# Cross attention on one core: inverse softmax sums go to all partitions through memory instead of through TensorE

### What is the reference?

```python
q = _rope(_rms_norm(q, q_norm_w), draft_position_ids)
k = _rope(_rms_norm(k, k_norm_w), full_position_ids)
k, v = jnp.repeat(k, N_REP, axis=1), jnp.repeat(v, N_REP, axis=1)
scores = jnp.einsum('bhqd,bhkd->bhqk', q, k) * SCALE
probs = jax.nn.softmax(scores, axis=-1)
attn = jnp.einsum('bhqk,bhkd->bhqd', probs, v)
```

### Which lines change?

Instead of four transposes and a copy, ScalarE stores the inverse sums of a step to memory after the first exponential of the next step, waits later in that step for the store, and loads them with one DMA that repeats the same 448 numbers on all 128 partitions. The multiplication of the output moves on VectorE from before the third maximum of the step to its end, just ahead of the reciprocal. The very last step keeps the old way. The tile of inverses now has two buffers and the order query, head. New events tie the parts together, and the turning of keys no longer waits for the copy of the inverse sums.

```diff
--- before.py
+++ after.py
@@ -2176,7 +2176,7 @@
...
-def cross_attention(nc, ahead_of, ctxT, xT_hi, xT_lo, tables, qT_src, q_scales, oT, next_w):
+def cross_attention(nc, inv_sums, ahead_of, ctxT, xT_hi, xT_lo, tables, qT_src, q_scales, oT, next_w):
...
@@ -2201,7 +2201,7 @@
...
         inv = [sb(f"inv{i}", [S, HQ]) for i in range(2)]
-        inv_all = sb("inv_all", [P, HQ, S])
+        inv_all = [sb(f"inv_all{i}", [P, S * HQ]) for i in range(2)]
         pT_hi = sb("pT_hi", [P, 4, HQ, S], F32R)
@@ -2243,8 +2243,10 @@
...
         inverted = ev("inverted", 4)
-        inv_turned = ev("inverse_turned", 4)
-        inv_kept = ev("inverse_kept", 4, 1)
+        inv_put = [ev(f"inverse_stored{i}", 2, step=16) for i in range(2)]
+        inv_in = [ev(f"inverse_spread{i}", 2, step=16) for i in range(2)]
+        last_turned, last_kept = ctx.sem("last_inverse_turned"), ctx.sem("last_inverse_kept")
+        act_ticks = ctx.sem("act_ticks")
         p_turned = ev("p_turned", N, 2)
@@ -2462,8 +2464,6 @@
...
                 wait(pe, kT_ready, b, i - 1)
-                if not (isinstance(b, int) and b == 0) and not (isinstance(b, int) and b == 1 and i == 0):
-                    wait(pe, inv_kept, b - 1, i - 1)
                 for j in range(KVH):
@@ -2485,15 +2485,13 @@
...
-            def turn_inv(b, i):
-
-
-                wait(pe, inverted, b, i)
-                wait(pe, inv_kept, b, i - 1)
-                wait(pe, kT_ready, *((b + 1, i) if not (isinstance(b, int) and b == B - 1) else (b, 3)))
+            def turn_last_inverse():
+
+                wait(pe, inverted, B - 1, 3)
+                wait(pe, kT_ready, B - 1, 3)
                 for j in range(HQ):
-                    mm = pe.transpose(ps_r[:, j * S:(j + 1) * S], inv[i % 2][:, j:j + 1].broadcast_to((S, P)), ident[0:S, 0:S])
-                mm.then_inc(inv_turned.sem, 1)
+                    mm = pe.transpose(ps_r[:, j * S:(j + 1) * S], inv[1][:, j:j + 1].broadcast_to((S, P)), ident[0:S, 0:S])
+                mm.then_inc(last_turned, 1)
...
@@ -2524,7 +2522,6 @@
...
                     pb, pi = before(b, i)
-                    turn_inv(pb, pi)
                     weigh(pb, pi, par if i else 1 - par)
@@ -2539,7 +2536,7 @@
...
             batches(pe, start, step)
-            turn_inv(B - 1, 3)
+            turn_last_inverse()
             weigh(B - 1, 3, 1)
@@ -2593,10 +2590,25 @@
...
-            def keep_inv(b, i):
-                wait(act, inv_turned, b, i)
-                wait(act, o_ready, b, i - 1)
-                act.activation(inv_all[:, :, :], ps_r[:, 0:HQ * S].rearrange("p (h q) -> p h q", h=HQ), ACT.Copy).then_inc(inv_kept.sem, 1)
+            def store_inverse(b, i):
+                wait(act, inverted, b, i)
+                carry(act, b, act_ticks)
+                act.dma_start(inv_sums[b, i], inv[i % 2][:, :]).then_inc(inv_put[i % 2].sem, 16)
+
+            def spread_inverse(b, i):
+                wait(act, inv_put[i % 2], b, i // 2)
+                carry(act, b, act_ticks)
+                if not isinstance(b, int) or b or i > 1:
+                    wait(act, o_ready, b, i - 2)
+                    carry(act, b, act_ticks)
+                every = inv_sums[b, i].rearrange("s h -> (s h)").unsqueeze(0).broadcast_to((P, S * HQ))
+                act.dma_start(inv_all[i % 2][:, :], every).then_inc(inv_in[i % 2].sem, 16)
+
+            def keep_last_inverse():
+                act.wait_ge(last_turned, 1)
+                wait(act, o_ready, B - 1, 1)
+                act.activation(inv_all[1][:, :].rearrange("p (q h) -> p h q", h=HQ),
+                               ps_r[:, 0:HQ * S].rearrange("p (h q) -> p h q", h=HQ), ACT.Copy).then_inc(last_kept, 1)
...
@@ -2616,15 +2628,17 @@
...
                 exp(b, i, 0, par)
+                if begun(b, i):
+                    store_inverse(*before(b, i))
                 exp(b, i, 1, par)
...
                     keep_v(nb, i, npar)
-                if begun(b, i):
-                    keep_inv(*before(b, i))
                 if more or i < 3:
                     high_q(*after(b, i))
+                if begun(b, i):
+                    spread_inverse(*before(b, i))
                 copy_pT(b, i, 0)
@@ -2637,7 +2651,6 @@
...
             k_sq.open(act)
-            inv_kept.open(act)
             act.sem_inc(c_hi_ready.sem, 1)
@@ -2646,7 +2659,7 @@
...
             batches(act, start, step, lambda: high_q(0, 0))
-            keep_inv(B - 1, 3)
+            keep_last_inverse()
             for c in range(NQ):
@@ -2713,14 +2726,18 @@
...
                 if not isinstance(b, int) or b or i > 1:
-                    wait(dve, inv_turned, b, i - 2)
+                    wait(dve, inv_put[i % 2], b, i // 2 - 1)
                 dve.reciprocal(inv[i % 2][:, :], total[:, :]).then_inc(inverted.sem, 1)
...
                 wait(dve, o_put[i % 2], b, i // 2 - 1)
-                wait(dve, inv_kept, b, i)
-                dve.tensor_tensor(ov[i % 2][:, :, :], ps_o[:, :, :], inv_all[:, :, :], ALU.mult).then_inc(o_ready.sem, 1)
+                if isinstance(b, int) and (b, i) == (B - 1, 3):
+                    dve.wait_ge(last_kept, 1)
+                else:
+                    wait(dve, inv_in[i % 2], b, i // 2)
+                dve.tensor_tensor(ov[i % 2][:, :, :], ps_o[:, :, :],
+                                  inv_all[i % 2][:, :].rearrange("p (q h) -> p h q", h=HQ), ALU.mult).then_inc(o_ready.sem, 1)
...
@@ -2741,12 +2758,12 @@
...
                     low_v(b + 1, i, 1 - par)
-                if begun(b, i):
-                    scale_o(pb, pi)
                 maximum(b, h, i, 2, par)
...
                 low_p(b, i, 1)
+                if begun(b, i):
+                    scale_o(pb, pi)
                 invert(b, i)
@@ -3122,6 +3139,7 @@
...
     x1 = dram("x1", (T, D))
+    inv_sums = dram("cross_inverse_sums", (B, KVH, S, HQ))
     rows_n = dram("x2_normed", (T + P, D))
@@ -3158,7 +3176,7 @@
...
     cross_out_w = CrossOutputWeights(nc, xwoT, o2T, beside)
-    ca = cross_attention(nc, cross_w, ctxT, *x1T, tables, qT, q_scales, o2T, cross_out_w)
+    ca = cross_attention(nc, inv_sums, cross_w, ctxT, *x1T, tables, qT, q_scales, o2T, cross_out_w)
     clear(nc, out_w, out1, cross_w, ca)
```

### What did one profiled run look like?

One profiled execution on the slowest core, in us unless ns is written; L12 is line 12 of the kernel. 1 busy time (PEld: TensorE's weight loads), 2 busy tenths in 40 slices (PEclk: granted clock), 3 DMA queues, 4 the chain that ended last, 5 costly groups with the idle time before them and its releaser, 6 DMA issues. The chain is left out here.

```text
span 2242.2 us, 37439 instructions
## 1 busy us (share of the span) xinstructions
PE 2103.8 (94%) x10873; PEld 1697.3 (76%) x10874; DVE 1416.5 (63%) x3266; ACT 948.3 (42%) x2030; POOL 860.3 (38%) x974
## 2 busy tenths in 40 slices
PE   6899999996899998699999999999999789959997
PEld 5788888884777777588888888888888678854443
DVE  6455555566888888477777777776777646553332
ACT  4233333334333333355665656565656522213332
POOL 5100000001666666545434443434334145644453
PEclk9999999997999999899999999999999999979999
DMA  7212121136344445342222222222221156435554
GB/s 237 79 59 71 55 75 56 56 109 204 119 146 147 150 144 172 105 129 65 66 74 81 65 64 74 76 64 64 72 64 34 52 192 192 137 109 96 128 92 66
DMA packets 290716, 226.32 MB, mean 101 GB/s; under 512 B 150162, under 2 KB 257282, under 8 KB 288322
## 3 DMA queue, kind: packets, MB, share of 16 engines
q1 hardware_dynamic: 276898, 190.46, 29.0%
q0 software_dynamic: 8736, 18.39, 4.7%
q10 hardware_dynamic: 4992, 16.37, 2.2%
HBM read 136.63 MB, written 88.53 MB: 100 GB/s over the span
## 5 line engine op out<-in xcount | busy, mean ns | idle before, releaser
L2586 ACT ACTIVATE ca_prob<-ca_ps_s,ca_down,ca_scales 112x487 f32<-112x487 f32 x256 | 193.9, 757 | 243.5 <-DVE ca_down L2711 243.5
L2400 POOL TENSOR_TENSOR ca_k<-ca_k 125x512 f32<-125x512 f32 x64 | 82.7, 1292 | 334.2 <-DVE ca_k L2674 334.2
L2707 DVE TENSOR_REDUCE ca_top<-ca_ps_s 112x1 f32<-112x487 f32 x256 | 168.5, 658 | 42.4 <-PE ca_ps_s L77 42.4
L650 POOL COPY sa_val<-lat_v 112x128 f32<-112x128 f32 (+1 forms) x64 | 19.4, 304 | 417.3 <-PE sa_ps_o L709 417.0
L2701 DVE TENSOR_TENSOR ca_pT_lo<-ca_ps_t,ca_pT_hi 125x448 fp32r<-125x448 f32 x256 | 152.8, 617 | 3.0 <-ACT ca_pT_hi L2594 3.0
L2485 PEld LDWEIGHTS ca_ps_t<-ca_ident,ca_prob 112*125 112x125 f32 x1024 | 132.2, 189 | 19.1 <-ACT ca_prob L2586 11.3
L2594 ACT ACTIVATE ca_pT_hi<-ca_ps_t 125x448 fp32r<-125x448 f32 x256 | 125.6, 545 | 48.3 <-PE ca_ps_t L2485 48.2
L2485 PE MATMUL ca_ps_t<-ca_ident,ca_prob 112*125 112x112 f32 x1024 | 133.7, 273 | 8.5 <-ACT ca_prob L2586 8.5
L2943 PE MATMUL ffn_ps_g<-expert_raw,ffn_xT 128*128 x280 | 133.6, 600 | 0.8 <-issue 0.8
L75 PE MATMUL sa_ps_q<-x0T_hi,qf_hi 128*128 128x448 f32 (+1 forms) x256 | 111.0, 434 | 6.4 <-DMA sa_xl<-x0T_lo 6.4
L75 PE MATMUL out_ps_y<-out_early_w_hi,out_early_o_hi 128*128 128x512 f32 x224 | 93.9, 419 | 23.4 <-DVE out_early_o_lo L1406 15.3
(11 more groups left out here) (336 smaller groups left out, 6385.9 us busy)
## 6 DMA issues: line engine op xcount, KB each, us to landing
self_outT<-sa_ov SPq DMA_DIRECT2D x64, 224.0 KB, 2.4
out_early_o_raw<-self_outT SPq DMA_DIRECT2D x56, 256.0 KB, 2.9
cross_qT<-out_qt SPq DMA_DIRECT2D x56, 256.0 KB
ca_q_raw<-cross_qT SPq DMA_DIRECT2D x64, 224.0 KB, 2.8
cross_outT<-ca_ov SPq DMA_DIRECT2D x64, 224.0 KB, 3.0
out_o_raw<-cross_outT SPq DMA_DIRECT2D x52, 256.0 KB, 3.7
expert_raw<-in_expert_w SPq DMA_DIRECT2D x8, 1536.0 KB, 7.0
ca_c_first<-in_ctxT SPq DMA_DIRECT2D x15, 750.0 KB, 5.1
```

The lines of the kernel that those rows point to most:

```text
L2400: pool.tensor_tensor(k1[0:m, :], k1[0:m, :], k2[0:m, :], ALU.add).then_inc(k_added.sem, 1)
L2586: act.activation(prob[j % 2][:, 0:KV], ps_s[j % 2][:, 0:KV], ACT.Exp, bias=down[:, j:j + 1], scale=scales[par][:, n:n + 1], accum_out=tota ...
L2707: dve.tensor_reduce(top[:, j:j + 1], ps_s[j % 2][:, 0:KV], AX.X, ALU.max, negate=True).then_inc(topped.sem, 1)
```

### How long did it take before?

| what | before |
|---|---|
| time, median of 3 runs | 2243.07 us |
| the three runs' own times | 2242.14, 2243.07, 2245.0 us |
| span of the profiled execution | 2242.2 us |
| TensorE busy in the span | 2103.8 us (94%) |
| VectorE, ScalarE, GpSimd busy | 1416.5, 948.3, 860.3 us |
| copies of the inverse sums (L2599) | 64, median 542 ns, starting from 970.6 to 1787.1 us |

### Faster or slower?

The edit saved 1.0% of the run time.

The changed kernel takes 2219.97 us, the median of four runs (2218.22 to 2221.9); the kernel before took 2242.61 us beside it (2240.39 to 2245.0). The ratio is 0.9898, with a 95% interval of 0.9887 to 0.991: 22.6 us, or 1.0%, faster.

What follows compares the result with a forecast made beforehand. The prediction took TensorE to set the pace where the change acts, except in the last batch. From 2243 us it took 25 for the transposes and gave back 4 at the end: 2222 us, between 2214 and 2238.

Steps and rivals of the forecast that it cites:

- The main term: TensorE, cross attention: four transposes and the slower product behind them leave 63 steps, 0.40 us each, 25 us saved.
- the changeover: TensorE, first weighing product after the transposes: lasts 0.45 us where the next lasts 0.37, put down to switching from transposes.
- The last sequence: Last batch, TensorE busy 77.98 of 87 us: no projections hide store and load, some 4 us given back.
- TensorE's clock: TensorE's granted clock: taken as full from 1300 to 1400 us; the sum has no term for it.
- The round trip in time: Store and spreading load: load lands in 2.8 us, near 1212.8, one microsecond ahead of the output's multiplication near 1214.
- The strongest way to the other side: Store and load 3 us later every step delay ScalarE and VectorE: 0.6 us more than saved, near 2260; slower 0.10.

### Why was the prediction right, and where its steps missed?

**The cause.** The kernel is faster because TensorE, which is busy for all of 100 us in the middle of the cross attention, no longer does four small transposes in 63 steps. The profile shows 0.40 us less a step. With four transposes of no use put back in 60 steps of the changed kernel, and the rest of the change left in place, it took 2241.35 us, where the kernel before took 2241.2; with one transpose instead of four in the old kernel it took 2224.81 us. With the later multiplication alone in the old kernel nothing changed (2241.48 us).

**The main term.** The prediction took 0.40 us a step for the transposes, from the start of one group to the start of the next and from the slower product behind it, 25 us in all. Pairs of sequences became 105.79 - 102.59 = 3.20 us shorter for eight steps, 0.40 us a step: the term is right in size. Its division was less so. It put 0.32 us down to the four transposes and 0.08 to the changeover; taking away three of them saved 0.28 us a step, 0.09 each, which leaves 0.12 us for the fourth and the changeover together.

**The last sequence.** The prediction gave back 4 us there, on the ground that TensorE has idle time and that no projections hide the round trip (the store to memory and the load from it). Some of the gain was lost, but less. From the start of the last sequence but one to the last exponential the stage became only 1.4 us shorter, where eight steps of 0.40 would have made 3.2; so some 1.8 us were given back. This is the term that was mis-sized.

The round trip is not needed for such a loss. With one transpose instead of four in the old kernel there is no round trip, and the same stretch became 0.84 us shorter, where a pair of sequences in the middle became 2.25 us shorter: 1.4 us were lost there too. In the changed kernel the trace shows one wait for the load in this stretch, of 0.33 us. With the useless transposes put back in the first five of these eight steps it took 89.74 us there, 1.97 us more than without them, 0.39 us for each; so the slots of these five steps are worth as much as in the middle. The last three steps had no transposes even so, and yet the stretch was 0.5 us longer than before (89.21 us).

The rows name a candidate that the prediction put at nothing, TensorE's clock. Its mean in this stretch was 0.96 of the full one before and 0.94 after, with two drops to 1.2 GHz before and three after; with one transpose it was also 0.94, with three drops, and with the later multiplication alone, where the stretch took the 89.21 us of before, 0.96 with two drops. Of 88 us, 0.02 is 1.8 us of TensorE's time at the full clock (an estimate from these rows). No run tried the clock or the round trip there by itself, so the cause of this loss stays open.

With 1.8 in place of 4 the sum of the forecast, 2243 - 25 + 4 = 2222, would be 2220 us; measured were 2219.97. That the two meet so closely is chance: the four runs lie 3.7 us apart.

**The round trip in time.** The prediction had the data ready one microsecond ahead of the multiplication. The numbers behind that missed, in opposite ways. It counted with a step of 12.96 us, the mean over the whole stage; in the middle a step took 105.79 / 8 = 13.22 us. The load lands in 3.3 us and not 2.8. But ScalarE's queue issues it before the copy of the next queries runs, at 1199.42 in a step whose copy began at 1199.79, and not after the copy's end. The multiplication of that step came at 1205.03, so the data were there some 2.3 us ahead.

**The strongest way to the other side.** The prediction saw it in a round trip that is late in every step, at 0.6 us a step more than is saved, and near 2260 us. That sum is wrong by its own words: 63 steps of 0.6 are 38 us on top of the 2243 of before, some 2281; 2260 is 38 us on top of the forecast. It did not come about. The store was late in 5 of 63 steps (4.4 us at most, 1.7 in the median), ScalarE then stood for 2.0 to 2.3 us, where in the same step of other sequences it stood for 1.5 to 2.0 us anyway, and the multiplication waited 2.3 us in all over the run. The sequences with such a step were no longer than the others, 51.20 to 51.38 us, since TensorE did not have to wait: between 1005 and 1700 us it waited 0.3 us in all.

**What was not foreseen.** The sums now lie by query and then head, and the multiplication reads every fourth one: it took 948 ns and not the 625 of before (medians). Reading in order brought it to 614 ns and left the sequences as long as they were. On the path of the end this would have been 20 us in 63 steps; beside a TensorE that is busy all the time it cost nothing that shows.

### What carries over to other kernels?

Where one engine is busy without a gap, count what leaves it from start to start of its neighbours in the timeline, not by the duration of an instruction: the four transposes are 0.26 us long each in the trace and cost 0.10 each, with the changeover counted in. Work moved from that engine to a DMA round trip cost nothing that shows here in the middle of the stage, where the data mostly landed before its reader's turn, and where it came late in a few steps TensorE did not wait. So look for the reader's slack in the step, and look apart at the stretch where the busy engine has gaps: there a saved slot need not shorten the step. A new layout for a spread operand should be read in the reader's order too, for the engine that bears it today may be the limit tomorrow.

### What did the runs show of the hardware?

A VectorE multiplication of 128 x 448 numbers whose SBUF operand is read with a step of four 32-bit elements took 948 ns, and 614 ns with the operand read in order. ScalarE's copy into the same layout, once in the last step, took 972 ns, and 545 ns when it wrote in order. The Trainium skill says in "Advanced Engine Details and Errata", section "Memory Cachelines", that SBUF has lines of 16 bytes and that accesses which each go to another line are slower; four elements of four bytes are such a step, and the two runs agree (948 against 614 ns); no run here has a step of two or three elements.

The issue of the load on ScalarE's queue went out ahead of a copy that stands before it in the program (1199.42 against 1199.79): the place of an issue in the program did not tell when its DMA was issued.

A store of 1.8 KB landed in 1.7 us in the median and in 4.4 us at most, and a load that repeats one row of 1.8 KB on 128 partitions in 3.3 us.

Near the end of the cross attention in the changed kernel TensorE was busy for 1.61 of 3 us (1716 to 1719 us) at the full clock; from 1720 to 1722 us its granted clock was 0.50 (1.2 GHz), and products of scoring started 0.41 us apart, where at the full clock they start 0.22 us apart.
